# Layer 1's one-hot fetch: eight pieces instead of seven, each piece tile by tile, with other places for its marking and its reading out

## The diff under test

The table's 49 blocks are cut into eight pieces, seven of six blocks and one of seven, where there were seven pieces of seven. Within a piece all blocks of one tile now come in a row, then the next tile. `MARKED` and `FETCHED` say which pieces are marked and multiplied at which group; the first piece of a round is marked ahead of the round's first message, the int16 list of sources is made at the end of the round before, and `taken` is split: tile 0 first, the other four behind the product. The round's first message multiplies the seven gathered tiles first and tile 0 last.

```diff
-        ERA = NB // PART
+        ERA = 8
+        PIECE = [NB * c // ERA for c in range(ERA + 1)]
...
+        MARKED = ((0, 1), (2, 3), (4,), (5, 6), (7,))
+        FETCHED = ((0, 1), (2, 3), (4,), (5,), (6, 7))
...
-                if u == 2 and len(era(it, u)):
+                if u == 0 and it is not ROUNDS:
                     load_booked_src(it)
...
+            def shorten_src(it):
+                act.wait_ge(g_src, 16 * BOOKED * (it + 1))
+                if not first(it):
+                    act.wait_ge(g_hot, it * ERA)
+                act.activation(src16[:, :, 0:ROW3], src_all.rearrange("p (r e) -> p r e", r=3), ACT.Copy)\
+                    .then_inc(g_src16, 1)
...
+                if u == SLOTS - 1 and fetching(it):
+                    shorten_src(it + 1)
...
                 if c == 0:
-                    pe.wait_ge(g_out, it + 1)
-                for i in range(PART):
-                    a = c * PART + i
-                    for t in range(BOOKED):
+                    pe.wait_ge(g_out, it * 2 + 1)
+                for t in range(BOOKED):
+                    for i, a in enumerate(range(PIECE[c], PIECE[c + 1])):
                         last = pe.matmul(p_got[t], hot[:, c % HOTS, i, t * P:(t + 1) * P],
...
-                v.wait_ge(g_done, it * ERA + max(c - HOTS + 1, 0) + 1)
+                if not first(it) or c >= HOTS:
+                    v.wait_ge(g_done, it * ERA + c - HOTS + 2)
...
             def message(g, it, u, ws):
                 w = ws[0]
                 lo, further, prev = window(u, "1_" + named(it, u, ws))
+                if u == 0 and fetching(it) and not first(it):
+                    marks(it, 0)
                 v.wait_ge(e1_fed, g + 1)
...
-                    if u == 0:
-                        taken(it)
-                    v.wait_ge(g_out, it + 1)
-                    v.tensor_tensor(rows[:, u, cut:TILES * D], got[:, u, :], p_attr[:, cut:TILES * D], ALU.mult)
+                    if u > 0:
+                        v.wait_ge(g_out, it * 2 + 1)
+                        v.tensor_tensor(rows[:, u, cut:TILES * D], got[:, u, :], p_attr[:, cut:TILES * D], ALU.mult)
                 v.wait_ge(e1.rows[u], gathered1(it, u))
-                v.tensor_tensor(rows[:, u, 0:cut], rows[:, u, 0:cut], p_attr[:, 0:cut], ALU.mult).then_inc(e1_msg, 1)
+                product = v.tensor_tensor(rows[:, u, 0:cut], rows[:, u, 0:cut], p_attr[:, 0:cut], ALU.mult)
+                if booked(it, u) and u == 0:
+                    taken(it, range(1))
+                    v.wait_ge(g_out, it * 2)
+                    v.tensor_tensor(rows[:, u, cut:TILES * D], got[:, u, :], p_attr[:, cut:TILES * D], ALU.mult)\
+                        .then_inc(e1_msg, 1)
+                    taken(it, range(1, BOOKED))
+                else:
+                    product.then_inc(e1_msg, 1)
                 v.wait_ge(e1.acc, g + 1)
```

More of the change, by code:

```diff
@@ L192, in gnn @@
         NB = FULL + 1
-        ERA = NB // PART
+        ERA = 8
+        PIECE = [NB * c // ERA for c in range(ERA + 1)]
         HC = 3 * ROW3
-        assert NB == ERA * PART and HC >= BOOKED * P
+        assert max(b - a for a, b in zip(PIECE, PIECE[1:])) <= PART and ERA % HOTS == 0 and HC >= BOOKED * P
         key_i = sb("key_i", [P, NB], INT32)
@@ L297, in gnn @@
         h_zero = sem("h_zero")
-        h_in = sems("h_in", ERA)
+        h_in = sems("h_in", ERA - 1)
         h_hi = sem("h_hi")
@@ L443, in gathered1, with fetching, piece @@
             return 16 * ((TILES - 1) * it + TILES)
[L445 to L450, removed]
+        def fetching(it):
+            return it is not ROUNDS and it is not ROUNDS - 1
+        MARKED = ((0, 1), (2, 3), (4,), (5, 6), (7,))
+        FETCHED = ((0, 1), (2, 3), (4,), (5,), (6, 7))
+        def piece(c):
+            return slice(PIECE[c], PIECE[c + 1])
         class Steps:
@@ L552, in load_booked_src @@
                 for k in range(BOOKED):
-                    at = ((it + 1) * SLOTS + k) * GE + P * (TILES - 1)
+                    at = ((it + (it is not ROUNDS - 1)) * SLOTS + k) * GE + P * (TILES - 1)
                     sp.dma_start(src_all[:, k * P:(k + 1) * P],
@@ L558, in load_table @@
             def load_table(c):
-                a, b = c * PART, (c + 1) * PART
+                a, b = PIECE[c], PIECE[c + 1]
                 full = min(b, FULL)
+                landed = h_in[min(c, ERA - 2)]
                 sp.dma_start(h32[:, a:full, :], table1[a * P:full * P, :].rearrange("(a p) d -> p a d", p=P))\
-                    .then_inc(h_in[c], 16)
+                    .then_inc(landed, 16)
                 if full < b:
-                    sp.dma_start(h32[0:N - FULL * P, FULL, :], table1[FULL * P:N, :]).then_inc(h_in[c], 16)
+                    sp.dma_start(h32[0:N - FULL * P, FULL, :], table1[FULL * P:N, :]).then_inc(landed, 16)
             plain = load_edges(e1, True)
@@ L776, in feed @@
                 act.activation(p_attr, attr[:, u, :], ACT.Copy).then_inc(e1_fed, 1)
-            def ahead(g, it, u, ws):
[L779 to L784, removed]
-                if first(it):
[L786 to L789, removed]
+            def shorten_src(it):
[4 more added lines that the diff above has]
+                    .then_inc(g_src16, 1)
+            def ahead(g, it, u, ws):
+                if first(it):
+                    if u == 0:
+                        shorten_src(it)
+                    for c in MARKED[u]:
+                        act.wait_ge(h_in[min(c, ERA - 2)], 16 if c < ERA - 2 else 48)
+                        act.activation(tab[:, piece(c), 0, :], h32[:, piece(c), :], ACT.Copy).then_inc(h_hi, 1)
                         act.wait_ge(h_rest, c + 1)
-                        act.activation(tab[:, piece, 1, :], h32[:, piece, :], ACT.Copy).then_inc(h_mid, 1)
+                        act.activation(tab[:, piece(c), 1, :], h32[:, piece(c), :], ACT.Copy).then_inc(h_mid, 1)
                 if g is not LAST:
                     feed(g + 1, it + (u + 1) // SLOTS, (u + 1) % SLOTS)
+                if u == SLOTS - 1 and fetching(it):
+                    shorten_src(it + 1)
             act.sem_inc(e1_msg, 1)
@@ L951, in gather_sum @@
                     due(pe, it, final)
-                for c in era(it, u):
-                    fetch(it, c)
+                if fetching(it):
+                    for c in FETCHED[u]:
+                        fetch(it, c)
             groups(pe, gather_sum, first_round=True)
@@ L1265, in split_and_mark, with taken @@
             def split_and_mark(it, c):
-                piece = slice(c * PART, (c + 1) * PART)
                 v.wait_ge(h_hi, c + 1)
-                v.tensor_tensor(h32[:, piece, :], h32[:, piece, :], tab[:, piece, 0, :], ALU.subtract).then_inc(h_rest, 1)
+                v.tensor_tensor(h32[:, piece(c), :], h32[:, piece(c), :], tab[:, piece(c), 0, :], ALU.subtract).then_inc(h_rest, 1)
                 marks(it, c)
                 v.wait_ge(h_mid, c + 1)
-                v.tensor_tensor(tab[:, piece, 2, :], h32[:, piece, :], tab[:, piece, 1, :], ALU.subtract).then_inc(h_tab, 1)
-            def taken(it):
+                v.tensor_tensor(tab[:, piece(c), 2, :], h32[:, piece(c), :], tab[:, piece(c), 1, :], ALU.subtract).then_inc(h_tab, 1)
+            def taken(it, tiles):
                 v.wait_ge(g_done, it * ERA + 1)
-                for t in range(BOOKED):
+                for t in tiles:
                     last = v.tensor_reduce(got[:, t, :], p_got[t].rearrange("p (k d) -> p d k", k=3), AX.X, ALU.add)
@@ L1312, in message @@
                         v.wait_ge(x1_v, before + k + 1)
-                for c in era(it, u):
-                    (split_and_mark if first(it) else marks)(it, c)
+                if fetching(it):
+                    for c in MARKED[u]:
+                        if first(it):
+                            split_and_mark(it, c)
+                        elif c > 0:
+                            marks(it, c)
                 if g is not LAST:
```

## The program it belongs to

```
h    = gelu(x_feat @ W_pre + b_pre)
msg  = h[src] * bases                      # 200,000 x 96
aggr = segment_sum(msg, dst, num_segments=n)
x    = x_feat + aggr
y    = gelu(gelu(x @ W1 + b1) @ W2 + b2)
out  = layernorm(x_feat_in + (x + y))
```

## The kernel as it stood

| what | value |
|---|---|
| time, median of 3 runs (lowest to highest) | 5577.91 us (5577.78 to 5587.78) |
| profiled execution: its time, its span | 5574.07 us, 5572.3 us |
| busy: PE, PEld, DVE, ACT, POOL | 50%, 38%, 44%, 23%, 50% of the span |
| granted TensorE clock, 400 us from 4100 | 0.80 |
| same stretch, busy of 400 us: PE, DVE, POOL | 278.5, 195.8, 184.3 us |
| fetch matmuls (L921) | 9310, 1558.5 us busy |
| marks (L1261) | 1862, 866.7 us busy |

### Its profile

The page is one execution under the profiler, slowest core; times in us unless marked ns, Lnnn a source line. Parts: engine busy times, 40 slices in busy tenths (PEclk is TensorE's granted clock), DMA queues, the critical chain, the costliest instruction groups (busy, mean ns, idle before and its releaser), DMA issues.

```text
span 5572.3 us, 66528 instructions
## 1 busy us (share of the span) xinstructions
PE 2808.8 (50%) x16652; PEld 2111.9 (38%) x16653; DVE 2430.5 (44%) x6233; ACT 1260.5 (23%) x3759; POOL 2786.1 (50%) x2950
## 2 busy tenths in 40 slices
PE   3232233332333333333367777767776666766676
PEld 2222222222222222222245555545554454544454
DVE  4333333333444444444444444444444444554454
ACT  2222232332333334334310101101111111111111
POOL 4555555555555555555354444444454444444443
PEclk6555555555555555555577777777887778777777
DMA  2111111111111111111222222222222222222221
GB/s 63 33 32 31 33 30 32 30 31 32 33 31 31 31 31 31 32 31 30 51 61 60 59 58 56 58 55 58 59 64 55 56 59 59 59 54 55 54 56 47
DMA packets 350814, 254.00 MB, mean 46 GB/s; under 512 B 253984, under 2 KB 278385, under 8 KB 350554
## 3 DMA queue, kind: packets, MB, share of 16 engines
q0 software_dynamic: 94016, 146.16, 11.9%
q1 hardware_dynamic: 241144, 99.08, 7.7%
q10 hardware_dynamic: 15394, 6.42, 0.5%
HBM read 244.10 MB, written 7.25 MB: 45 GB/s over the span
## 4 chain that ended last, share of the span: by engine, by line
PE 29%; issue 24%; another core or an unknown queue 22%; DVE 15%; ACT 5%; DVEq 3%; ACTq 2%; POOL 0%; DMA 0%; POOLq 0%
PE bank L921 21%; PE bank L907 4%; DVE hot L1261 4%; ACT onehot L675 2%; PE bank L857 2%; DVE score L1160 2%; DVEq L1077 1%; DVE node L1278 1%; DVE score L1144 1%; DVE score L1149 1%; DVE other L1139 1%; DVE newp L1151 1%; DVE top_diag L1120 1%; ACT onehot L705 1%
## 5 line engine op out<-in xcount | busy, mean ns | idle before, releaser
L623 POOL DMA_INDIRECT rows<-table,src_i x2890 | 2733.1, 946 | 2740.2 <-DMA src_i<-in_src_dram 1846.0
L921 PE MATMUL bank<-node,hot 128*128 128x288 bf16 x9310 | 1558.5, 327 | 531.6 <-issue 485.6
L921 PEld LDWEIGHTS bank<-node,hot 128*128 128x128 bf16 x9310 | 1011.2, 111 | 1034.6 <-issue 687.6
L1261 DVE TENSOR_SCALAR hot<-node,key 128x642 bf16<-128x642 int16 x1862 | 866.7, 539 | 804.2 <-remote 675.8
L857 PE MATMUL bank<-onehot,rows 128*97 128x72 f32 (+1 forms) x3136 | 601.4, 369 | 1089.0 <-ACT onehot L705 876.5
L857 PEld LDWEIGHTS bank<-onehot,rows 128*97 128x97 f32 x3136 | 545.9, 281 | 1129.5 <-issue 1054.9
L907 PE MATMUL bank<-onehot,rows 128*96 128x72 f32 (+1 forms) x3136 | 392.2, 292 | 262.4 <-DVE acc L1298 191.6
L907 PEld LDWEIGHTS bank<-onehot,rows 128*96 128x96 f32 x3136 | 382.9, 207 | 286.2 <-DVE acc L1298 183.1
L774 ACT ACTIVATE pair<-dst_i 128x8 f32<-128x8 int32 x196 | 35.2, 180 | 1952.6 <-DVE rows L1295 1496.9
L675 ACT ACTIVATE onehot<-iota,far_dst 128x72 f32 (+1 forms) x1568 | 385.2, 328 | 26.3 <-issue 3.5
L853 PE MATMUL bank<-top_diag,ones 40*128 40x40 f32 (+1 forms) x392 | 132.3, 438 | 474.6 <-issue 255.6
(11 more groups left out here) (167 smaller groups left out, 2133.6 us busy)
## 6 DMA issues: line engine op xcount, KB each, us to landing
attr<-in_edge_attr_dram SPq DMA_DIRECT2D x190, 336.0 KB
rows<-table,src_i POOLq DMA_INDIRECT x2890
node<-in_src_dram SPq DMA_DIRECT2D x190, 64.0 KB
attr<-in_edge_attr_dram SPq DMA_DIRECT2D x190, 48.0 KB
src_i<-in_src_dram SPq DMA_DIRECT2D x200, 4.0 KB, 2.9
dst_i<-in_dst_dram SPq DMA_DIRECT2D x200, 4.0 KB
src_i<-in_src_dram SPq DMA_DIRECT2D x190, 3.5 KB, 1.5
dst_i<-in_dst_dram SPq DMA_DIRECT2D x190, 3.5 KB
```

Of the source, the lines that this page charges most:

```text
L623: pool.indirect_dma_start(rows[:, u, j * width:(j + 1) * width], None, table, bass.IndirectOffsetOnAxis(ap=src_i[:, u, j:j + 1], axis=0))\
L921: last = pe.matmul(p_got[t], hot[:, c % HOTS, i, t * P:(t + 1) * P], tab[:, a, :, :].rearrange("p k d -> p (k d)"), start=a == 0, stop=a = ...
L1261: last = v.tensor_scalar(hot[:, c % HOTS, i, :].rearrange("p (r e) -> p r e", r=3), src16[:, :, 0:ROW3], key[:, a:a + 1], None, ALU.is_equal)
```

## On the chip

Slower: a run takes 2.7% more time than it did.

The changed kernel takes 5721.09 us (median of 9 runs, 5699.91 to 5731.15) beside 5577.61 us for the kernel before (10 runs): ratio 1.0266, 95% interval 1.0241 to 1.0291; the two medians by themselves are 143 us apart, a quotient of 1.0257. The forecast was 5503 us. The granted TensorE clock is not what changed: in stretches of 400 us from 2900 to 5300 us it was 0.77 to 0.80 in both kernels.

The account below looks back on a forecast made before the run. TensorE was taken to bound layer 1; 29 us off the wait for the addition and 40 us of mark waits make 69 us, about 75 us over 38 rounds, giving 5503 us, 8 times in 10 between 5415 and 5595 us.

Parts of the forecast that it names:

- the stalls inside the fetch: TensorE's unexplained stalls in layer 1's fetch, 424.6 us or 12 us a round; the sum of gains left them unchanged.
- The turn: Between rounds, the product moves ahead of the wait for the last piece: 0.84 us off the chain, 29 us over 35 rounds.
- the 39.8 us wait for marks: At the turn of each round, the first piece's wait for its marks, 39.8 us in 39 waits, should go whole.
- The sum: At the turn, 29 us and 40 us make 69 us over 35 rounds, about 75 us over 38.
- The matmul order: In the fetch, matmuls in a row into one bank should cost nothing; the window sum already runs 16 in 1.47 us.
- The rival: Fetch stalls grow with matmuls between window sums: 3 us a round, 114 us in all, ending at 5617 us; slower overall 0.21.

## Looking back

### Why the prediction was wrong

**Main cause.** VectorE's addition of a group's sums frees the buffer into which GpSimd then gathers seven tiles. The change is slower because it brings two of these releases so close that their gathers join into a second row of 14 without a pause, whose second half slows TensorE to about a matmul in two microseconds while the 65 matmuls of the round's last two pieces and, in 15 of 36 rounds, a final chunk (the last products and the layer norm of 384 nodes) stand there. One more wait, on GpSimd alone, that keeps these two groups of gathers apart took the changed kernel from 1.0266 of the time before to 0.9939 (5565.1 us beside 5604.9); and with three of seven gathers in both kernels the changed one was 12.3 us faster than the other. The loss needs the gathers. What is not shown to come from the join is the half of the loss that lies with the final chunk: a round with one took 4.8 us more than a round without before, 9.7 in the changed kernel, and still 9.2 with the gathers kept apart, where every kind of round became 4 to 5 us shorter than in the changed kernel.

**The step that failed.** In its sum the prediction took the stalls inside the fetch, 424.6 us, as a fixed cost that "nothing in the profile explains", and looked only at the turn from one round to the next. The profile did show with what they go: each one lay inside or just behind a row of gathers without a pause. In the changed kernel TensorE's time with no wait behind it rose from 13.5 to 17.1 us a round (fetch and window sums together), and with the gathers kept apart it was 13.6. Whoever sets GpSimd's rows beside TensorE's sees that; the list of waits alone, which says "issue", does not show it. With the stalls as a function of the gathers' timing, a change that moves the window sums moves the stalls.

**The turn.** The forecast was 29 us off the window sum's wait for VectorE's addition. 165.5 us became 99.2 and in the turns looked at closely the wait was 2.40 us for 3.86, but the total is no clean measure of the shorter chain: with the gathers kept apart the changed kernel waits 165.3 us. The cleaner sign is the pair of kernels with three of seven gathers, 107.1 us for 129.8 from 2900 to 4600 us. The forecast that the 39.8 us wait for marks goes whole failed: 36.4 us stayed, now before the fourth group's piece, whose marks are written only after that group's message (VectorE's product and addition). With other places for the pieces that wait was 0.9 us.

**The sum.** Of the 75 us forecast, little could arrive. In whole rounds the second group's addition came 3.9 us earlier behind the first, and the third's at 27.1 us against 26.7 before, since the row of 14 gathers that starts 2.7 us after the first addition holds TensorE until it ends. With three gathers a group, the waits for the addition and for marks fell by 129.8 - 107.1 + 31.6 - 5.7 = 48.6 us from 2900 to 4600 us, so the gain at the turn is real; 21.9 us came back as the final chunk's wait for ScalarE (31.1 us for 9.2) and 22.0 us as "issue" (33.3 for 11.3).

**The final chunk.** The prediction's sum has no term for it. In the changed kernel a round with one takes 9.7 us more than a round without, before it was 4.8. This is one in its timeline:

```profile
4034.52 5.82 PE L931 MATMUL bank<-node,hot 128*128 128x288 bf16 x30 [1.62 <-DVE hot L1272]
...
4051.02 3.27 DVE L1272 TENSOR_SCALAR hot<-node,key 128x642 bf16<-128x642 int16 x7 [12.40 <-remote]
...
4052.51 1.59 PE L937 MATMUL bank<-acc,w1s 96*96 x2 [10.86 <-DVEq L405]
4054.33 0.74 ACT L789 ACTIVATE node<-node 128x642 int16<-128x642 int32 x1 [14.77 <-DVE hot L1272]
...
4056.71 0.58 ACT L767 ACTIVATE colw<-bank,b1s 96x384 f32<-96x384 f32 x1
...
4057.34 1.59 PE L940 MATMUL bank<-colw,w2s 96*96 96x384 f32 x2 [3.24 <-ACT colw L767]
```

The fetch of the piece before had its last matmul by 4040.3 us, yet VectorE's marks start at 4051.02 us, when the row of gathers has ended, and the chunk's first product at 4052.51. Then the list of sources (L789), which the change put ahead of the chunk on ScalarE, and a load of its table stand before the Gelu of L767: it starts at 4056.71, while its product had ended at 4054.10. With the gathers kept apart, rounds with a chunk still take 76.7 us where they took 74.5 before, and those without take 67.5 us for 69.7, so the run with the gathers apart gained elsewhere more than it lost here. That ScalarE's new order makes up this rest is argued from the timeline and was not tried; with three gathers a group a chunk's round took 8.8 us more than one without in the changed kernel and 7.7 in the other, a difference of 1.2 us where it is 4.9 us with all seven.

**The matmul order.** That a row of matmuls into one bank costs nothing was right: with that order alone put back the changed kernel took 5738.3 us, ratio 1.0245 beside 1.0266. The starts are 122.5 ns apart in both orders. The Trainium skill, "TensorE: Matmul & The Clock Gate", section "Part 1: The HAM clock gate", gives the spacing at full clock as the columns over 2.4 GHz and about 2.5 ns; for 288 columns that is an estimate of 122.5 ns, and the trace agrees.

**The rival.** The prediction's way to slower let the stalls depend on how many matmuls stand in a row between window sums, 5617 us. The side was right and the mechanism was not: in the changed kernel the stall often falls on a window sum of 16 passes (in one round they take from 4000.0 to 4014.0 us, in its turn 1.55 us), and rows of 60 matmuls run through in 7.52 us when they stand in the first 6.5 us of a row of gathers.

**What stays open.** A second row of 14 is not a loss everywhere: with one forced into the kernel before, by holding back the third slot's gathers, the time stayed (ratio 0.9986, 0.9961 to 1.0011), because, in rounds without a final chunk, the stretch that the held gathers left got 6.7 us shorter and the next 7.5 us longer. The theory of the rows of 14 had forecast a loss of 35 to 125 us there and missed. That the loss depends on the work that stands under a row's second half is read from these steps; no run moved that work alone. Nor did a run split the row of 14 that starts 2.7 us after a round's first addition, which both kernels have, so how much a wait of this kind would give the kernel before is not known. With the pieces placed as two, one, two, two, one the changed kernel took 5682.2 us (1.0146), so the places take back less than half of the loss.

### What to carry to other kernels

When an engine's idle time says only "issue", set the rows of every other engine and of the DMA issues beside it before it is taken as fixed; a stall that always begins and ends with another engine's activity moves when that activity moves. A change that frees buffers sooner also bunches what those buffers release: ask how long the released work takes and whether the next release comes before it is done. Here one wait that spaced the gathers gave back more than the whole rearrangement had cost.

### What the runs showed of the hardware

I had not expected that gathers on GpSimd slow other engines' instruction flow. In the kernel before, behind 6.6 us of gathers without a pause (10.0 us in a row of 14, medians) TensorE begins to stall; in two such stretches of the changed kernel its instructions start 0.7 to 2.8 us apart, SyncE needs 7.11 us to issue five transfers that take 2.37 in the next round, and VectorE, which waits for a matmul that started at 3999.87 us, gets on only at 4013.74, after a wait of 12.95 us. With a pause of 3.18 us between two rows of seven, 49 matmuls ran in 6.16 us where five had taken 10.6 us without it, and rows of three gathers (3.4 us) leave almost no stall, 11.3 us in the fetch for 424.6. Whether the number of gathers, their bytes or their descriptors bring it about, and in which part of the chip, no run here tells.

The Trainium skill, "SBUF — State Buffer", section "Who interferes with whom", says that TensorE and ScalarE "never wait on anyone". That is said of SBUF ports, and the stalls here need not be at one; but as a rule for planning this trace does not bear it out, since some 640 us of TensorE's time in 2500 us went with GpSimd's gathers in the kernel before.
